# Local attention on Trainium2: one PSUM bank per item for norms and scores, values beside V, and a layernorm whose scaling reads and writes PSUM

## What was changed

Norms and scores of item n both lie in bank 4 + n % 2. Values lie in banks 2 and 3, V and the hidden part in bank 3. Waits follow the banks. The variance is taken into the upper quarter of bank 7, so the centred values stay in PSUM; the scaling by gain and deviation is one operation that reads PSUM and writes PSUM, and the bias is added from PSUM. The stage that held the gain's product in SBUF (`gains`) and its tile `xg` go away. All other stages keep their places in every engine's list.

```diff
-        B_NORM, B_SCORE, B_V, B_WO, B_FFN = 2, 4, 5, 6, 7
-        B_VALUES = B_NORM, B_NORM + 1
+        B_V, B_ITEM, B_WO, B_FFN = 3, (4, 5), 6, 7
+        B_VALUES = B_V - 1, B_V
...
 def project_v(n):
                     if before["hidden"]:
                         e.wait_ge(f_gu, 3 * before["hidden"])
+                    if before["values"]:
+                        e.wait_ge(s_oev, before["values"])
...
 def norms(n):
                 e.wait_ge(s_sq, n + 1)
-                if before["values"]:
-                    e.wait_ge(s_oev, before["values"])
-                before["norms"] += 1
-                e.matmul(PS[:, B_NORM, 0:2 * HALF], ONES, sq[:, p, 2 * HALF:4 * HALF], start=True, stop=True)
+                if n >= 2:
+                    e.wait_ge(s_exp, n - 1)
+                e.matmul(PS[:, B_ITEM[n % 2], 0:2 * HALF], ONES, sq[:, p, 2 * HALF:4 * HALF], start=True, stop=True)
...
 def scores(n):
                 e.wait_ge(s_kn, n + 1)
-                if n:
-                    e.wait_ge(s_exp, n)
-                e.matmul(PS[:, B_SCORE, 0:4 * DH], IDB[:, :], MSKB[:, j, :], start=True, stop=False,
+                e.matmul(PS[:, B_ITEM[n % 2], 0:4 * DH], IDB[:, :], MSKB[:, j, :], start=True, stop=False,
...
 def values(n):
                 e.wait_ge(s_pt, n + 1)
                 e.wait_ge(s_vev, n // 2 + 1)
-                e.wait_ge(s_ln, before["norms"])
-                if before["values"]:
-                    e.wait_ge(s_oev, before["values"])
+                if n:
+                    e.wait_ge(s_oev, n)
+                e.wait_ge(s_vev, before["project_v"])
+                if before["hidden"]:
+                    e.wait_ge(f_gu, 3 * before["hidden"])
                 before["values"] += 1
...
 def variance(f):
-                e.wait_ge(f_xg, f + 1)
-                e.matmul(PS[:, B_FFN, 0:HALF], MEAN, c2[:, :], start=True, stop=True).then_inc(f_var, 1)
+                e.wait_ge(f_sq, f + 1)
+                e.matmul(PS[:, B_FFN, HALF:2 * HALF], MEAN, c2[:, :], start=True, stop=True).then_inc(f_var, 1)
...
 def hidden(f):
                 e.wait_ge(s_vev, before["project_v"])
+                if before["values"]:
+                    e.wait_ge(s_oev, before["values"])
                 before["hidden"] += 1
...
-            def gains(f):
-                l = f // 2
-                e.wait_ge(f_sq, f + 1)
-                e.tensor_scalar(xg[:, :], PS[:, B_FFN, 0:HALF], CO[:, l * NV + C_G:l * NV + C_G + 1], None,
-                                ALU.mult).then_inc(f_xg, 1)
...
 def normed(f):
                 e.wait_ge(f_rs, f + 1)
-                e.tensor_tensor(xg[:, :], xg[:, :], rstd[:, :], ALU.mult).then_inc(f_n, 1)
+                scaled = PS[:, B_FFN, HALF:2 * HALF]
+                e.scalar_tensor_tensor(out=scaled, in0=PS[:, B_FFN, 0:HALF],
+                                       scalar=CO[:, l * NV + C_G:l * NV + C_G + 1], in1=rstd[:, :],
+                                       op0=ALU.mult, op1=ALU.mult).then_inc(f_n, 1)
                 e.wait_ge(f_n, f + 1)
-                e.tensor_scalar(hl[:, :], xg[:, :], CO[:, l * NV + C_B:l * NV + C_B + 1], None,
+                e.tensor_scalar(hl[:, :], scaled, CO[:, l * NV + C_B:l * NV + C_B + 1], None,
                                 ALU.add).then_inc(f_h, 1)
```

More of the change, by code:

```diff
@@ L113, in build @@
         rstd = sb("rstd", [P, HALF])
-        xg = sb("xg", [P, HALF])
         hl = sb("hl", [P, HALF])
@@ L217, in build @@
         f_sq = sem("f_sq")
-        f_xg = sem("f_xg")
         f_var = sem("f_var")
@@ L434, in rounds @@
                         stage(n)
-        B_NORM, B_SCORE, B_V, B_WO, B_FFN = 2, 4, 5, 6, 7
-        B_VALUES = B_NORM, B_NORM + 1
+        B_V, B_ITEM, B_WO, B_FFN = 3, (4, 5), 6, 7
+        B_VALUES = B_V - 1, B_V
         def local_pe(e):
-            before = dict(values=0, norms=0, project_v=0, hidden=0)
+            before = dict(values=0, project_v=0, hidden=0)
             def project(n):
@@ L497, in norms @@
                         a = c * HALF + u * WIN
-                        i = e.matmul(PS[q, B_NORM, 2 * HALF + u:2 * HALF + u + 1], sq[:, p, a:a + WIN],
+                        i = e.matmul(PS[q, B_ITEM[n % 2], 2 * HALF + u:2 * HALF + u + 1], sq[:, p, a:a + WIN],
                                      ONES[:, r.start:r.start + 1], start=True, stop=True)
@@ L513, in scores @@
                         a = j * HALF + u * WIN
-                        i = e.matmul(PS[q, B_SCORE, u * DH:(u + 1) * DH],
+                        i = e.matmul(PS[q, B_ITEM[n % 2], u * DH:(u + 1) * DH],
                                      qk[r, p, c * HALF + u * WIN:c * HALF + (u + 1) * WIN],
@@ L663, in norms @@
                 e.wait_ge(s_ssq, n + 1)
-                e.activation(rl[:, p, :], PS[:, B_NORM, 0:260], ACT.Ln, bias=KC[:, 0:1],
+                e.activation(rl[:, p, :], PS[:, B_ITEM[n % 2], 0:260], ACT.Ln, bias=KC[:, 0:1],
                              scale=NSCALE).then_inc(s_ln, 1)
@@ L680, in exps @@
                 for u in (2 * h, 2 * h + 1):
-                    x = e.activation(pe_[:, p, u * DH:(u + 1) * DH], PS[:, B_SCORE, u * DH:(u + 1) * DH],
+                    x = e.activation(pe_[:, p, u * DH:(u + 1) * DH], PS[:, B_ITEM[n % 2], u * DH:(u + 1) * DH],
                                      ACT.Exp, bias=nb[:, p, u:u + 1], scale=rq[:, n % 4, u:u + 1],
@@ L710, in deviation @@
                 e.wait_ge(f_var, f + 1)
-                e.activation(rstd[:, :], PS[:, B_FFN, 0:HALF], ACT.Ln, bias=KC[:, 2:3]).then_inc(f_ln, 1)
+                e.activation(rstd[:, :], PS[:, B_FFN, HALF:2 * HALF], ACT.Ln, bias=KC[:, 2:3]).then_inc(f_ln, 1)
                 e.wait_ge(f_ln, f + 1)
@@ L800, in maxima @@
                 e.wait_ge(s_sc, n + 1)
-                top = PS[:, B_SCORE, 4 * DH:4 * DH + 4]
-                e.tensor_reduce(top, PS[:, B_SCORE, 0:4 * DH].rearrange("p (u k) -> p u k", u=4),
+                top = PS[:, B_ITEM[n % 2], 4 * DH:4 * DH + 4]
+                e.tensor_reduce(top, PS[:, B_ITEM[n % 2], 0:4 * DH].rearrange("p (u k) -> p u k", u=4),
                                 AX.X, ALU.max).then_inc(s_mx, 1)
@@ L899, in local_dve @@
                 (quantize, 7, 1), (quantize, 7, 2), (middle, 1, -1), (rotary, 4, 2), (turn, 4, 0),
-                (quantize, 7, 3), (sums, 4, 1), (gains, 1, -1), (quantize, 7, 4), (keys, 4, 2),
+                (quantize, 7, 3), (sums, 4, 1), (quantize, 7, 4), (keys, 4, 2),
                 (partners, 4, 3), (normed, 1, -1), (maxima, 4, 2), (quantize, 7, 5), (rotary, 4, 3),
```

## What the kernel has to compute

```python
for i in range(DEPTH):                                   # DEPTH = 6
    x = attn_layer(shift_tokens(x), Wqkv[i], q_scale[i], k_scale[i], Wo[i]) + x
    x = ffn_layer(shift_tokens(x), ln_g[i], ln_b[i], W1[i], b1[i], W2[i], b2[i]) + x

def attn_layer(x, Wqkv, qs, ksc, Wo):                    # 16 heads of 64
    q, k, v = split(x @ Wqkv)
    q, k = l2norm(q) * qs, l2norm(k) * ksc
    q, k = rotary(q), rotary(k)
    attn = softmax(mask(q @ k.T * 8))                    # 32 queries against 64 keys
    return (attn @ v) @ Wo

def ffn_layer(x, g, bln, W1, b1, W2, b2):
    xn = (x - mu) / sqrt(var + 1e-05) * g + bln
    a, gate = split(xn @ W1 + b1)
    return a * gelu(gate) @ W2 + b2
```

## Baseline

| | before |
|---|---|
| median of 3 runs | 449.36 us |
| profiled execution, its time | 448.45 us |
| its span on the slowest core (core 5) | 446.2 us |
| spans of the 8 cores | 439.5 to 446.2 us |
| PE (TensorE) busy | 387.9 us, 87% |
| DVE (VectorE) busy | 315.4 us, 71% |
| ACT (ScalarE) busy | 309.2 us, 69% |
| POOL (GpSimd) busy | 218.7 us, 49% |
| share of the chain that ended last | PE 56%, DVE 20%, ACT 11%, issue 7% |

### One profiled run, no edit

The page is one execution under the profiler, slowest core; times in us unless marked ns, Lnnn a source line. Parts: engine busy times, 40 slices in busy tenths (PEclk is TensorE's granted clock), DMA queues, the critical chain, the costliest instruction groups (busy, mean ns, idle before and its releaser), DMA issues.

```text
span 446.2 us, 18442 instructions; the slowest of 8 cores (439.5 to 446.2 us)
## 1 busy us (share of the span) xinstructions
PE 387.9 (87%) x7636; PEld 311.6 (70%) x7636; DVE 315.4 (71%) x851; ACT 309.2 (69%) x927; POOL 218.7 (49%) x241
## 2 busy tenths in 40 slices
PE   7869887799998989898989898989899887598786
PEld 6647566577776877777877787777777776465675
DVE  2679987567573776767676767676867685998396
ACT  2559842678885887878787878888888773465350
POOL 1063352677572839494848475755555100566010
PEclk9989999999996999999999999999999999999999
DMA  6992006000034000600051005100000000000000
GB/s 158 316 327 82 1 1 189 3 5 3 3 99 142 4 1 5 225 16 4 3 199 46 1 4 192 51 3 3 4 4 3 2 2 0 2 1 0 3 1 13
DMA packets 10479, 23.72 MB, mean 53 GB/s; under 512 B 1086, under 2 KB 8476, under 8 KB 9628
## 3 DMA queue, kind: packets, MB, share of 16 engines
q1 hardware_dynamic: 10396, 22.54, 16.0%
HBM read 22.40 MB, written 0.13 MB: 50 GB/s over the span
## 4 chain that ended last, share of the span: by engine, by line
PE 56%; DVE 20%; ACT 11%; issue 7%; SPq 2%; DMA 2%; POOL 1%; DVEq 0%; ACTq 0%; POOLq 0%
PE PS L461 10%; PE PS L481 5%; PE PS L551 5%; PE PS L493 4%; PE PS L538 4%; PE PS L514 3%; PE PS L1042 3%; PE PS L1031 3%; PE PS L498 3%; PE PS L576 2%; PE PS L1015 2%; DVE xg L846 2%; DMA MSK<-in_mask 2%; DVE rt L769 2%; ACT sq L647 2%
## 5 line engine op out<-in xcount | busy, mean ns | idle before, releaser
L681 ACT ACTIVATE SH<-PS,nb,rq 128x64 f32<-128x64 f32 x192 | 75.1, 396 | 17.8 <-DVE nb L805 17.6
L937 POOL TENSOR_TENSOR qk<-t,rt 128x512 f32<-128x512 f32 x48 | 61.1, 1273 | 34.4 <-DVE t L779 32.6
L928 POOL TENSOR_TENSOR rt<-rt,LT 128x512 f32<-128x512 f32 x48 | 61.3, 1277 | 25.4 <-DVE rt L769 25.1
L461 PE MATMUL PS<-XS,WL 128*128 128x128 f32 x384 | 55.8, 290 | 3.5 <-issue 2.0
L945 POOL TENSOR_TENSOR SH<-SH,rs 128x256 f32<-128x256 f32 x48 | 29.3, 611 | 55.8 <-DVE rs L814 55.6
L461 PEld LDWEIGHTS PS<-XS,WL 128*128 128x128 f32 x384 | 48.0, 196 | 10.3 <-issue 7.8
L790 DVE TENSOR_SCALAR rq<-rn 128x4 f32<-128x4 f32 x48 | 11.7, 244 | 38.8 <-ACT rn L669 38.8
L681 ACT ACTIVATION_READ_ACCUMULATOR SH<-PS,nb,rq 128x1 f32 x192 | 37.3, 194 | 0.0
L493 PE MATMUL PS<-sq,MAT 128*128 128x256 f32 x96 | 31.0, 405 | 7.0 <-ACT sq L647 6.4
L910 POOL TENSOR_SCALAR LT<-TAB,CO 128x256 f32<-128x256 f32 x24 | 26.6, 1112 | 20.1 <-DMA MSK<-in_mask 20.1
L647 ACT ACTIVATE sq<-PS 128x512 f32<-128x512 f32 x48 | 28.6, 596 | 10.8 <-DVE rt L769 10.2
(11 more groups left out here) (193 smaller groups left out, 920.0 us busy)
## 6 DMA issues: line engine op xcount, KB each, us to landing
WL<-in_wl SPq DMA_DIRECT2D x6, 2048.0 KB, 9.4
WB<-in_w SPq DMA_DIRECT2D x8, 512.0 KB, 8.1
W<-in_f SPq DMA_DIRECT2D x6, 341.0 KB
WM<-in_wmod SPq DMA_DIRECT2D x2, 384.0 KB, 7.7
W<-in_f SPq DMA_DIRECT2D x6, 128.0 KB
TAB<-in_tabs SPq DMA_DIRECT2D x1, 512.0 KB, 7.9
WG<-in_wgu SPq DMA_DIRECT2D x2, 128.0 KB, 5.8
W<-in_f SPq DMA_DIRECT2D x6, 42.5 KB
```

What stands on the lines that cost most here:

```text
L461: m = e.matmul(PS[:, n % 2, i * HALF:(i + 1) * HALF], WL[:, l % 2, w:w + P], x, start=True, stop=True)
L681: x = e.activation(pe_[:, p, u * DH:(u + 1) * DH], PS[:, B_SCORE, u * DH:(u + 1) * DH], ACT.Exp, bias=nb[:, p, u:u + 1], scale=rq[:, n % 4 ...
L928: e.tensor_tensor(x, x, table, ALU.mult).then_inc(s_t2, 1)
L937: e.tensor_tensor(qk[:, p, :], t1[:, p, :], rt[:, p, :], ALU.add).then_inc(s_add, 1)
```

## A guess before measuring

TensorE was taken to set the pace; a new wait of 0.65 us less a gain of 0.3 us gave 0.35 us a round, times 12 +4.2 us: 449.4 to 453.6 us. Predicted was 453.5 us, range 447 to 457.5 us.

## On the chip

Run time went up by 1.8%.

| | before | after |
|---|---|---|
| median | 449.46 us (4 runs) | 457.21 us (4 runs) |
| ratio | 1 | 1.0182, 95% interval 1.0145 to 1.0219 |
| profiled execution, its time | 448.45 us | 458.11 us |
| its span on the slowest core | 446.2 us | 456.3 us |
| spans of the 8 cores | 439.5 to 446.2 us | 448.1 to 456.3 us |

The change makes the kernel 1.8% slower, about 8.2 us by the ratio (0.0182 x 449.46; the two medians lie 7.8 us apart), although VectorE has 9.9 us less to do. In the rounds read here the granted clock does not explain it. Here are two whole rounds in the steady part, from the operation that ends one feed-forward to the same operation two rounds later, before and then after. Columns: stretch, its length, busy time of each engine with its count, TensorE's granted clock (1.00 is full speed), DMA share and GB/s.

A forecast was written before the change was run, and what follows sets the result against it.

The forecast's parts named there:

- TensorE sets the pace, and a delay in its list moves the whole round: TensorE runs its list nearly without a gap, so a wait added or removed moves each of the twelve rounds.
- The new wait: Second values stage of a round waits for V's eviction behind the exponentials; values start about 0.65 us later.
- The layernorm's product and bias get faster, and the gate starts about 1 us earlier: Layernorm before the gate: product and bias reading PSUM take about 0.7 us together; gate starts about 1 us earlier.
- What is left of that gain: Hidden matmuls, waiting for the values' eviction, start near 207.03 in place of 207.34; everything behind gains about 0.3 us.
- The sum: Over twelve rounds: 0.65 - 0.3 = 0.35 us a round, +4.2 us in all, from 449.4 to 453.6 us.
- The strongest way to the other side: Gate's 1.07 us wait comes off in full, later gaps absorb half the new wait: 8.6 us off, 440.8 us.
- The waits taken away: Scores' waits for the exponentials before them go away; they cost next to nothing before.

## Looking back

### Why the kernel became slower, and where the prediction missed

**The main cause.** Putting the attention's values into the bank where V is projected makes the second values stage of each round wait until ScalarE has evicted V, and that eviction stands behind exponentials in ScalarE's list. In the round read closely TensorE starts the values 1.87 us after the projections ahead of them, where it took 1.09 us. With the new banks alone the kernel took 461.25 us, 2.4% more than before. With all of the change, and only that one eviction moved ahead of the exponentials in ScalarE's list, it took 452.48 us, 0.3% over the kernel before, in place of 1.8%. The layernorm's gain did not make up for it: alone it took 1.9% off the kernel before (442.74 us), but the hidden part of the feed-forward, now in the same bank, waits for the values' eviction and gives that gain back.

**TensorE sets the pace, and a delay in its list moves the whole round: right.** Two steady rounds took 47.09 us in place of 45.76 us at a granted clock of 1.00 (the 2.4 GHz level) in both, 0.67 us a round. A round can be split in two. From the end of one feed-forward to the layernorm's product of the next (which holds the new wait of the values) it took 18.29 and 18.54 us in these two rounds, in place of 17.70 and 17.68. From the product to the feed-forward's last operation it took 5.13 us in both, in place of 5.30 and 5.08.

**The new wait, put at 0.65 us a round: right in place and kind, a little too small.** By this split it cost 0.59 us in one round and 0.86 us in the next, 0.72 us on average. The prediction let the values start 0.07 us after the end of the eviction, without a row for that figure. They started 0.26 us after it (220.22 to 220.48). Of this, 0.12 us is one more wait in the values' list, for the gated product, which had long been made: a values stage early in the trace, ahead of any feed-forward, does not have that wait and started 0.14 us after the eviction, and with the wait taken out for the whole kernel the gap was 0.14 us in the later rounds too. The page Perfetto Trace Analysis of the Trainium skill, in its section on DVE / Act engine instructions, says that the reported end of such an instruction is the moment when it pushes its semaphore update, which other engines see only later. A gap that stays at 0.14 us without the extra wait agrees with that, but the traces do not tell how much of it is the signal.

**The layernorm's product and bias get faster, and the gate starts about 1 us earlier: right where the product had been held, in seven of twelve rounds.** In the round read closely product and bias took 0.36 and 0.35 us in place of 1.34 and 0.29, and the gate started 0.90 us earlier. In the next one the product had taken 0.29 us and the bias 1.17 us, and the gate came 0.76 us earlier. That VectorE was held by GpSimd fits the traces: in the kernel before, the product took 1.26 to 1.34 us in the seven rounds in which a GpSimd operation had started 0.07 to 0.15 us ahead of it. In four rounds VectorE was first, by 0.01 to 0.04 us, and then the product took 0.29 us and the bias behind it 1.17 us. After the change all twelve products recorded took 0.36 us, and in the round read closely the same GpSimd operation had again started 0.08 us ahead. The Trainium skill says the same in SBUF — State Buffer, section Who interferes with whom: a VectorE instruction with two SBUF inputs, or in a two-port mode, contends with GpSimd, and one with at most one SBUF input outside those modes does not.

**What is left of that gain, put at 0.3 us a round: the step that failed.** At the feed-forward's last operation it was 0.17 us in one round and a loss of 0.05 us in the next, 0.06 us on average. Two things were wrong. First, the prediction took one round, in which the product was held, for all twelve; in the next one the hidden part had already started at +2.32 us from the product, and the new wait lets it start at +2.30 us. Second, the prediction saw the wait of the hidden part for the values' eviction, but started the hidden matmuls 0.08 us after its end, and they started 0.15 us after it (210.00 to 210.15). In the kernel before, the gate had already started 0.14 us after the bias it waited for. And the wait empties TensorE: without it the hidden part began 0.74 us after the gate's start, overlapping the gate's recorded end, and took 0.83 us; behind the wait it began 1.40 us after the gate and took 0.90 us. With the hidden part moved to a bank that was free, the last operation came 4.40 us after the product's start in place of 5.13 us, so that wait took 0.73 us in each of the two rounds. The kernel then took 451.34 us, 1.65% less than the changed kernel, and a small part of this is the values' shorter gap: 0.12 of 0.86 us in a steady round. On top of the new banks the layernorm part was worth 0.6%, alone 1.9%.

**The sum.** Predicted was 0.65 - 0.3 = 0.35 us a round and 4.2 us in all. The two steady rounds give 0.72 - 0.06 = 0.66 us and 12 x 0.66 = 7.9 us, near the 8.2 us of the measured ratio. Of the 0.31 us missing in a round, 0.07 us are the wait's and 0.24 us the gain's, and since the forecast was a difference, it came out at half. The time of 457.21 us was still within the range of 447 to 457.5 us, near its upper end.

**The strongest way to the other side** (the gate's whole wait of 1.07 us comes off because ScalarE's evictions move earlier too, and half of the new wait is absorbed) did not happen: the values' eviction still stood behind the table load (1.28 us) and the squares, at +1.77 us from the product in both kernels. Its time of 440.8 us lay outside the prediction's own range, and half of 0.65 us is 0.33 us, not the 0.35 us it used.

**The waits taken away** (scores for the exponentials before them) had been said to cost next to nothing. In the waits from 80 to 330 us of the kernel before they came to 0.9 us in one single wait, and with the two new waits gone, but the items' norms and scores in their own banks, the kernel took 446.49 us, 0.9% less than before, and nothing beyond the layernorm's gain of 1.9% appeared. What the missing 1.0% is was not shown. Some 2.7 us of it lie in two rounds in which TensorE's granted clock averaged 0.96 there and 1.00 with the layernorm part alone.

### What to carry to other kernels

When banks are shared in another way, list for each new wait what stands ahead of the releasing operation in its engine's list. Here a bank shared with something that is evicted late cost its next user a stall in every round, and moving that eviction ahead of the exponentials undid most of it without touching the banks. A gain and a new wait behind it must be followed as one chain: here 0.90 us became 0.17 us because the next matmuls waited for an eviction that no one had made earlier. Read more than one round before multiplying by twelve: the next round had no such gain to give. And where a forecast is a small difference of two terms, price each restart of TensorE behind a wait (from 0.05 us after the squares to 0.26 us after V's eviction here) and not only the wait.

### What the runs showed of the hardware

- TensorE's first matmuls behind a ScalarE operation that they waited for started 0.05 us (norms behind the squares), 0.15 us (hidden part behind the values' eviction) and 0.26 us (values behind V's eviction) after its recorded end. The weight load of the values was recorded 0.03 us ahead of them, so it had waited too. The squares and the norms behind them in the trace after the change:

```profile
215.99 0.59 ACT L648 ACTIVATE sq<-PS 128x512 f32<-128x512 f32 x1
...
216.63 0.70 PE L492 MATMUL PS<-sq,MAT 128*128 128x256 f32 x2 [0.20 <-ACT sq L648]
```

- A wait in the list whose condition has long been met still cost time when it stood behind the one that held TensorE: with the wait for the gated product the values started 0.25 us or more after V's eviction ended, without it 0.14 or 0.15 us, in the first round of the changed kernel and wherever this stage waited with the hidden part in a free bank.
- A VectorE product of 128 x 128 with both inputs in SBUF took 0.28 or 0.29 us in five of the twelve rounds before the change and 1.26 to 1.34 us in the other seven; it was the long time wherever a GpSimd operation had started 0.07 to 0.15 us before it. With one input and the output in PSUM it took 0.36 us each time. On this critical chain the form that is slower by 0.07 us and was never held was the better one. The timeline of the kernel before has the round in which VectorE was first, and the bias then ended at 274.99, 0.08 us after the GpSimd operation:

```profile
273.50 0.29 DVE L846 TENSOR_TENSOR xg<-xg,rstd 128x128 f32<-128x128 f32 x1
273.51 1.40 POOL L928 TENSOR_TENSOR rt<-rt,LT 128x512 f32<-128x512 f32 x1 [1.01 <-DVE rt L769]
273.82 1.17 DVE L848 TENSOR_SCALAR hl<-xg,CO 128x128 f32<-128x128 f32 x1
```
